# The last feed-forward layer: row norms and quantisation moved from VectorE to GpSimd, and the rounding merged into a column eviction fed by f32 transposes

**Profiler page.** How to read it: one execution, slowest core, us unless ns; L and a number is a source line. 1 busy time by engine, 2 the same in 40 slices (tenths; PEclk the granted TensorE clock), 3 DMA queues, 4 the chain that set the end, 5 groups by cost and what they waited for, 6 DMA issues and landing times.

```text
span 678.7 us, 14223 instructions
## 1 busy us (share of the span) xinstructions
PE 554.8 (82%) x5262; PEld 341.4 (50%) x5262; DVE 432.6 (64%) x1173; ACT 329.0 (48%) x567; POOL 137.6 (20%) x187
## 2 busy tenths in 40 slices
PE   4876999887897995659997999799982689995686
PEld 3753555575662222236664655566761256663133
DVE  5755899757573658558886263254445578996775
ACT  3663776635434551437774222122210367774787
POOL 3455111111010001600001017023232302221110
PEclk9996999959766998759999699899995779996556
DMA  6399820003399000479103801341107573000001
GB/s 174 80 285 308 171 56 2 3 0 100 100 221 214 1 0 0 109 145 163 57 28 114 286 9 55 67 86 44 44 28 162 113 138 58 29 2 1 0 16 47
DMA packets 46195, 59.71 MB, mean 88 GB/s; under 512 B 9041, under 2 KB 37073, under 8 KB 43825
## 3 DMA queue, kind: packets, MB, share of 16 engines
q1 hardware_dynamic: 42000, 48.03, 29.7%
q0 software_dynamic: 3168, 10.38, 6.0%
q10 hardware_dynamic: 960, 0.40, 0.2%
HBM read 38.91 MB, written 19.88 MB: 87 GB/s over the span
## 4 chain that ended last, share of the span: by engine, by line
PE 51%; DVE 23%; issue 12%; ACT 6%; DMA 4%; POOL 2%; SPq 1%; POOLq 0%; DVEq 0%; ACTq 0%
DVE negm L719 6%; PE chain_ps L693 6%; PE score_ps L655 4%; PE prob_ps L675 3%; PE chain_ps L1776 3%; PE score_ps L1761 3%; PE prob_ps L1762 3%; PE chain_ps L714 3%; PE prob_ps L1497 2%; PE prob_ps L680 2%; PE prob_ps L467 2%; POOL rows_dram L1904 2%; PE chain_ps L709 2%; PE prob_ps L665 2%; DVE xn L1043 2%
## 5 line engine op out<-in xcount | busy, mean ns | idle before, releaser
L719 DVE TENSOR_REDUCE negm<-score_ps 128x8 f32<-128x1024 f32 x96 | 117.4, 1223 | 31.2 <-PE score_ps L655 29.6
L807 ACT ACTIVATE probs<-prob_ps 128x1024 f32<-128x1024 f32 x96 | 95.0, 1023 | 3.4 <-PE prob_ps L680 2.4
L1022 POOL TENSOR_TENSOR rstd<-vareps,neg_half 128x4 f32<-128x4 f32 x24 | 24.9, 1035 | 228.2 <-DVE vareps L776 228.2
L693 PE MATMUL chain_ps<-probs,v_in 128*18 128x128 f32 x1536 | 63.2, 281 | 2.0 <-issue 1.4
L801 ACT ACTIVATE maxrows<-prob_ps 128x512 bf16<-128x512 bf16 x48 | 28.7, 597 | 41.7 <-PE prob_ps L665 41.7
L693 PEld LDWEIGHTS chain_ps<-probs,v_in 128*18 128x18 f32 x1536 | 34.6, 99 | 16.6 <-issue 8.9
L1809 ACT ACTIVATE tws<-score_ps 128x512 f32<-128x512 f32 x23 | 13.7, 597 | 58.1 <-PE prob_ps L1762 58.1
L1840 DVE TENSOR_TENSOR tws<-tws,prob_ps 128x512 f32<-128x512 f32 x23 | 15.8, 689 | 37.4 <-ACT tws L1809 37.4
L675 PE MATMUL prob_ps<-maxrows,selb 48*128 48x512 bf16 x192 | 38.8, 401 | 0.0
L1909 POOL DMA_INDIRECT y_dram<-yo,xr x23 | 22.0, 957 | 65.7 <-DVE yo L1852 65.7
L795 ACT ACTIVATE attT<-chain_ps 128x128 f32<-128x128 f32 x48 | 13.3, 277 | 44.1 <-PE chain_ps L709 44.1
(11 more groups left out here) (352 smaller groups left out, 1309.4 us busy)
## 6 DMA issues: line engine op xcount, KB each, us to landing
qk_parts<-parts SPq DMA_DIRECT2D x48, 192.0 KB, 5.1
wmoe<-qk_parts SPq DMA_DIRECT2D x48, 128.0 KB, 5.4
wmoe<-in_L_ffn_W SPq DMA_DIRECT2D x24, 256.0 KB, 6.1
v_rows<-wmoe SPq DMA_DIRECT2D x12, 432.0 KB, 5.6
v_in<-v_rows SPq DMA_DIRECT2D x12, 432.0 KB, 3.3
wmoe<-qk_parts POOLq DMA_DIRECT2D x24, 128.0 KB, 7.2
k_own<-qk_parts SPq DMA_DIRECT2D x24, 128.0 KB, 4.8
k_own<-qk_parts POOLq DMA_DIRECT2D x12, 128.0 KB, 5.9
```

Source lines behind the costliest of these rows:

```text
L693: mm = pe.matmul(chain_of(n)[OW * j:OW * j + 18, pair * P:(pair + 1) * P], w, probs[:, pair, half * 512 + j * P:half * 512 + (j + 1) * P], ...
L719: dve.tensor_reduce(negm[:, n % 2, pair, :], score_ps[:].rearrange("p f (h k) -> p (f h) k", h=GH), AX.X, ALU.max, negate=True).then_inc(s ...
L807: act.activation(probs[:, pair, :], prob_ps[pair][:].rearrange("p f n -> p (f n)"), ACT.Exp, scale=float(1 / np.sqrt(HD))).then_inc(s_exp, 1)
L1022: pool.tensor_tensor(rstd[:, cs], vareps[:, cs], neg_half[:, 0:CB], ALU.pow).then_inc(s_rstd, 1)
```

**Old kernel.**

| what | value |
|---|---|
| median time of three runs | 686.38 us |
| profiled execution: its own time, its span | 680.67 us, 678.7 us |
| TensorE, VectorE, ScalarE, GpSimd busy, share of the span | 82%, 64%, 48%, 20% |
| last update of attention (VectorE, line 760) starts | 622.65 us |
| first gelu (ScalarE, line 2072) starts | 625.58 us |
| last update of the result (VectorE, line 1977) starts | 675.63 us |
| granted TensorE clock, 612 to 629 us; 629 to 664 us; 664 to 679 us | 0.63; 0.50; 0.61 |
| one GpSimd power of 128x4; one GpSimd add of 128x512 (line 2121) | 1.13 us; 1.28 us |
| chunk maximum on VectorE (line 1934), 128x512 | 0.69 us |
| line 733 on VectorE, 128x16: alone; beside the GpSimd add | 0.22 us; 0.92 us |

**Computes.**

```python
x = x + _L3_xattn_ref(_layernorm(x), ctx_1024, ctx_1024, ...)   # 16 heads of 8
x = x + _L3_ffn_ref(_layernorm(x), w1, b1, w2, b2)

def rmsnorm(x):
    return x * rsqrt(mean(x * x, axis=-1, keepdims=True) + 1e-5)
def act_quant(x):
    scale = 127.0 / clip(max(abs(x), axis=-1, keepdims=True), 1e-05)
    return clip(round(x * scale), -128.0, 127.0) / scale
def weight_quant(w):                                            # to -1, 0, 1
    scale = 1.0 / clip(mean(abs(w)), 1e-05)
    return clip(round(w * scale), -1.0, 1.0) / scale
def bitlinear(x, w, b):
    return einsum('bsd,fd->bsf', act_quant(rmsnorm(x)), weight_quant(w)) + b
h = gelu(bitlinear(x, w1, b1))                                  # 128 -> 512
return bitlinear(h, w2, b2)                                     # 512 -> 128
```

**Modification.** Rows of the last feed-forward layer are normed and quantised by GpSimd. It does this for chunks 0 and 1 within the last attention, where VectorE keeps only their maxima and scales (at i = 7, 8, 11 and 12), and TensorE transposes both chunks ahead of the last batch's output projection. GpSimd norms chunk 2 within the attention too, and does the quantisation of chunk 2 and all of chunk 3 behind it. ScalarE's rounding pass is gone: TensorE transposes the f32 rows that VectorE quantised, and the column eviction subtracts MAGIC while it writes bf16. ScalarE touches the Gelu function once behind the last exponential. The lag is five steps and not six, and the last chunk's scales and stores are made in two groups of two tiles. The diff, cut to its core:

```diff
+                if l == 2 and i == B - 1:
+                    act.activation(table[:], eps6[:], ACT.Gelu)
...
+                    if c < 2:
+                        bit_pool_rows(pool, c)
+                        bit_pool_residual(pool, c)
+                        bit_pool_quant(pool, c)
+                    if c == 2:
+                        bit_pool_rows(pool, c)
...
-        BIT_LAG = CB + 2
+        BIT_LAG = CB + 1
         BIT_STEPS = B + BIT_LAG + 2
+        BIT_GROUPS = ((0, CB), (CB, CB), (2 * CB, CB), (3 * CB, CB // 2), (3 * CB + CB // 2, CB // 2))
+
+        def bit_rows(c):
+
+            return xn[:, c] if c < 2 else ctx_in[:, c - 2]
...
-            def rows_norm(c):
-                dve.wait_ge(s_brs, c + 1)
-                dve.wait_ge(s_tr, past(tjob(st, c) - 2))
-                xc = xn[:, c % 2]
-                for k in range(CB):
-                    b = c * CB + k
-                    ins = dve.tensor_scalar(xc[:, k, :], x_sb[:, b, :], mv[:, b, 0:1], rs1[:, b:b + 1],
-                                            ALU.subtract, ALU.mult)
-                ch.step(ins)
-                ch.step(dve.tensor_reduce(bq[:, c, 0], xc, AX.X, ALU.max, apply_absolute_value=True))
-
-            def rows_quant(c):
-
-                u, q, xc = c % 2, bq[:, c], xn[:, c % 2]
-                ch.step(scale_pair(q, bsc[:, 2:3]))
-                for k in range(CB):
-                    ins = dve.tensor_scalar(xc[:, k, :], xc[:, k, :], q[:, 1, k:k + 1], MAGIC, ALU.mult, ALU.add)
-                ins.then_inc(s_xn, 1)
-                rec, rest = brec[:, 0], brec[:, 1]
-                ch.step(dve.reciprocal(rec, q[:, 2]))
-                dve.wait_ge(s_brt, max(c - 1, 0))
-                ch.step(dve.tensor_copy(rp[:, u, :, 0:3], rec.unsqueeze(2).broadcast_to([P, CB, 3])))
-                ch.step(dve.tensor_tensor(rest, rec, rp[:, u, :, 0], ALU.subtract))
-                ch.step(dve.tensor_copy(rp[:, u, :, 3:5], rest.unsqueeze(2).broadcast_to([P, CB, 2])))
-                dve.tensor_tensor(rp[:, u, :, 5], rest, rp[:, u, :, 3], ALU.subtract).then_inc(s_brp, 1)
...
+            def rows_peak(c):
+                dve.wait_ge(s_brn, c + 1)
+                ch.step(dve.tensor_reduce(bq[:, c, 0], bit_rows(c), AX.X, ALU.max, apply_absolute_value=True))
+
+            def rows_scale(c):
+                ch.step(scale_pair(bq[:, c], slice(0, CB), bsc[:, 2:3]))
+                dve.reciprocal(brec[:, c, 0], bq[:, c, 2]).then_inc(s_bsc, 1)
...
             def first(i):
-                if i == B - 1:
-                    rows_norm(0)
-                    rows_quant(0)
+                for c in range(2):
+                    if i == c * CB + CB + 3:
+                        rows_peak(c)
+                    if i == c * CB + 2 * CB:
+                        rows_scale(c)
 
             def steps():
-                rows_norm(1)
-                rows_quant(1)
+                rows_peak(2)
+                rows_scale(2)
+                ends = [at + n - 1 for at, n in BIT_GROUPS]
+                quants = [at for at, n in BIT_GROUPS]
                 for i in range(BIT_STEPS + 1):
-                    c, k = i // CB, i % CB
                     if i < B:
                         ins = peak(i)
-                        if k == CB - 1:
+                        if i in ends:
                             ch.step(ins)
-                            squares(c)
-                    if k == 0 and 0 < c <= NC:
-                        scales(c - 1)
-                    if 0 <= i - BIT_LAG + 1 < B:
-                        quant(i - BIT_LAG + 1)
-                    if 0 < c < NC - 1 and k == 1:
-                        rows_norm(c + 1)
-                    if 0 < c < NC - 1 and k == 2:
-                        rows_quant(c + 1)
+                            squares(ends.index(i))
+                    n = i - BIT_LAG + 1
+                    if n in quants:
+                        scales(quants.index(n))
+                    if 0 <= n < B:
+                        quant(n)
+                    if i == CB:
+                        rows_peak(3)
+                    if i == CB + 1:
+                        rows_scale(3)
...
+        def bit_columns_pe(pe, c):
+            t = tjob(ST_BIT, c)
+            pe.wait_ge(s_xn, past(t - NC))
+            pe.wait_ge(s_xT, past(t - 2))
+            if c > 2:
+                pe.wait_ge(s_brr, c)
+            for k in range(CB):
+                mm = pe.transpose(bank[c % 2][:, k * P:(k + 1) * P], bit_rows(c)[:, k, :], ident)
+            mm.then_inc(s_tr, 1)
+
+        def bit_first_columns_pe(pe):
+            for c in range(2):
+                bit_columns_pe(pe, c)
...
             def transposes(n):
                 v = n % 2
-                pe.wait_ge(s_bqb, past(n))
+                pe.wait_ge(s_bq, past(n))
                 pe.wait_ge(s_bt, past(n - 2))
-                o = bank[4 + v][:, 0:FF // 2].bitcast(BF16)
+                hk = hg[:, n // CB % 2, n % CB, :]
                 for f in range(FK):
-                    mm = pe.transpose(o[:, f * P:(f + 1) * P], hq[:, v, f * P:(f + 1) * P], identb[:])
+                    mm = pe.transpose(bank[4 + v][:, f * P:(f + 1) * P], hk[:, f * P:(f + 1) * P], ident)
                 mm.then_inc(s_btp, 1)
...
-            def rounded(n):
-
-                act.wait_ge(s_bq, past(n))
-                act.wait_ge(s_btp, past(n - 2))
-                act.activation(hq[:, n % 2, :], hg[:, n // CB % 2, n % CB, :], ACT.Copy, bias=-MAGIC).then_inc(s_bqb, 1)
-
             def columns(n):
                 act.wait_ge(s_btp, past(n))
-                act.activation(hqT[:, n % 2, :], bank[4 + n % 2][:, 0:FF // 2].bitcast(BF16), ACT.Copy).then_inc(s_bt, 1)
+                act.activation(hqT[:, n % 2, :], bank[4 + n % 2][:], ACT.Copy, bias=-MAGIC).then_inc(s_bt, 1)
...
+        def bit_pool_rows(pool, c):
+            pool.wait_ge(s_brs, c + 1)
+            for k in range(CB):
+                b = c * CB + k
+                ins = pool.tensor_scalar(bit_rows(c)[:, k, :], x_sb[:, b, :], mv[:, b, 0:1], rs1[:, b:b + 1],
+                                         ALU.subtract, ALU.mult)
+            ins.then_inc(s_brn, 1)
+
+        def bit_pool_residual(pool, c):
+            xs = slice(c * CB, (c + 1) * CB)
             if c == 0:
                 pool.wait_ge(s_av, past(2 * (2 * B + CB - 1) + 1))
-            xs = slice(c * CB, (c + 1) * CB)
             pool.wait_ge(s_xup, past(upd(ST_ATT[2], c * CB + CB - 1)))
             pool.tensor_tensor(xall[:, xs, :], x_sb[:, xs, :], over(b2row[:], CB), ALU.add).then_inc(s_bx2, 1)
 
+        def bit_pool_quant(pool, c):
+
+            u, xc = c % 2, bit_rows(c)
+            rec, rest = brec[:, c, 0], brec[:, c, 1]
+            pool.wait_ge(s_bsc, c + 1)
+            for k in range(CB):
+                ins = pool.tensor_scalar(xc[:, k, :], xc[:, k, :], bq[:, c, 1, k:k + 1], MAGIC, ALU.mult, ALU.add)
+            ins.then_inc(s_xn, 1)
+
+            def step(ins, k):
+                ins.then_inc(s_brq, 1)
+                pool.wait_ge(s_brq, 3 * c + k)
+            pool.wait_ge(s_brt, max(c - 1, 0))
+            step(pool.tensor_copy(rp[:, u, :, 0:3], rec.unsqueeze(2).broadcast_to([P, CB, 3])), 1)
+            step(pool.tensor_tensor(rest, rec, rp[:, u, :, 0], ALU.subtract), 2)
+            step(pool.tensor_copy(rp[:, u, :, 3:5], rest.unsqueeze(2).broadcast_to([P, CB, 2])), 3)
+            pool.tensor_tensor(rp[:, u, :, 5], rest, rp[:, u, :, 3], ALU.subtract).then_inc(s_brp, 1)
+
         def bit_pool(pool):
-            for c in range(NC):
-                q = bq[:, c]
-                pool.wait_ge(s_bms, past(c))
-                pool.tensor_tensor(q[:, 6], q[:, 5], neg_half[:, 0:CB], ALU.pow).then_inc(s_bpw, 1)
+            def power(g):
+                c, ks = group(g)
+                pool.wait_ge(s_bms, past(g))
+                pool.tensor_tensor(bq[:, c, 6, ks], bq[:, c, 5, ks], neg_half[:, ks], ALU.pow).then_inc(s_bpw, 1)
+            bit_pool_quant(pool, 2)
+            bit_pool_rows(pool, 3)
+            bit_pool_residual(pool, 2)
+            power(0)
+            bit_pool_quant(pool, 3)
+            bit_pool_residual(pool, 3)
+            for g in range(1, len(BIT_GROUPS)):
+                power(g)
...
-            attention_dve(dve, ch, 2, bit_rows)
+            bit_beside, bit_steps = bit_dve(dve, ch)
+            attention_dve(dve, ch, 2, bit_beside)
...
-            attention_pe(pe, 2)
+            attention_pe(pe, 2, None, bit_first_columns_pe)
```

More of the change, by code:

```diff
@@ L297, in build_program @@
         bq = sb("bq", [P, NC, 8, CB])
-        brec = sb("brec", [P, 2, CB])
+        brec = sb("brec", [P, NC, 2, CB])
+        table = sb("table", [P, 1])
         rp = sb("rp", [P, 2, CB, 32], BF16)
@@ L305, in build_program @@
         free = free[:, 2 * CB * FF:].bitcast(BF16)
-        xqT, hq, hqT = (free[:, k * 2 * CW:(k + 1) * 2 * CW].rearrange("p (u n) -> p u n", u=2) for k in range(3))
```

(90 more changed lines are left out.)

**Outcome.** Run time went down by 2.8%.

The kernel after took 666.52 us (median of five runs, 664.15 to 672.14) against 686.43 us before: ratio 0.9723, 95% interval 0.9685 to 0.9762. In a second set of runs, on another chip, the unchanged kernel after took 671.35 us against 687.44 us: ratio 0.9775, interval 0.9731 to 0.982. So it is faster by 16 to 20 us. Here and in the experiments some runs fell in a slower state; the medians count them, the ratios and intervals leave them out.

The account below looks back on a forecast made before the run. TensorE and VectorE together were taken to bound the last attention, ScalarE the feed-forward layer. Gains of 23 us less 11 us of losses make 12 us off 686.43 us: 674 us predicted, from 665 to 683.

Parts of the forecast that it names:

- the attention: Last attention: 4.2 us of VectorE row work removed, against about 3, 1 and 1 us added; forecast -0.8 us net.
- the way into the layer: Start of the feed-forward layer: gelu 1 follows about 1.3 us behind gelu 0, worth near 4 us.
- the later columns less the late power: Feed-forward layer: perhaps 3 us gained on waits for columns, less quant 0 about 3 us late; forecast 0.
- the merged rounding less TensorE's clock: Feed-forward tiles: 9.9 us of ScalarE rounding removed, less 3 us of loss for TensorE's clock; forecast 6.9 us.
- the two groups: Last chunk of the feed-forward layer: two groups shorten the drain by about 2 us.
- The attention's tail: End of the last attention: VectorE's work on chunk 0's rows ahead of the last two batches goes, 4.2 us.
- Waits for later columns: Feed-forward layer, behind the first gelus: shorter waits for columns give perhaps 3 us.
- What is added to the attention: Loss: about 3 us of VectorE maxima and scales, 1 us waiting beside GpSimd, 1 us for columns before the last projection.
- The rounding pass: ScalarE, feed-forward layer: 0.62 us removed in each of 16 tiles, 9.9 us.
- The late first power: GpSimd, between last update and the stage's first power: some 10 us of serial work makes quant 0 about 3 us late.
- My way to the other side: TensorE stays at 1.2 GHz, GpSimd's row work is twice the estimate: 688 us; slower by over 0.5% got chance 0.05.
- TensorE's clock: Feed-forward layer: a never-resting TensorE should regain the high clock for part of the stage; 3 us of loss taken.

**Why the prediction was right, and which of its terms were not.**

The forecast was 674 us, 12 us below before, with a range of 665 to 683 us. The kernel took 666.5 us, and 671.4 us in a second set, so direction and range held; the gain was larger, 15.6 us by the traces and 16 to 20 us by the measured times. The traces explain 15.6 us; why the first set of runs showed 4 us more is open.

That the range held was in part luck. Measured gains against the forecast, both net of their losses: the attention 3.5 us (forecast -0.8), the way into the layer 5.1 (4), the later columns less the late power 3.1 (0), the merged rounding less TensorE's clock 3.8 (6.9), the two groups 0.1 (2). Three terms were 8.5 us too low together, two were 5.0 us too high, and the errors largely cancelled.

**Main cause.** The rows of the last feed-forward layer were taken out of VectorE's way: in the attention, GpSimd norms and quantises chunks 0 and 1, and behind it VectorE has no rows to norm or quantise. The traces are compared over the stretch from GpSimd's first power for chunk 0 of the last layer, still within the attention, to the end of the last update of the result, called the marker. It fell from 104.6 to 89.0 us. With this part alone (the rounding pass put back) it fell to 92.8 us: 11.8 of 15.6 us. The early Gelu touch and the two groups were in that kernel too. The merged rounding gave the other 3.8 us on top, and 2.5 us when it was made alone. Of the 11.8 us, 4.2 are owed to GpSimd doing chunks 0 and 1: with their norms and quantisations back on VectorE at the same early places the marker was 93.2 and not 89.0 us. The other 7.6 us (an estimate, if the parts add) come from the early place and from the rest of the row work.

**The attention's tail (forecast 4.2 us): right.** Before, VectorE did chunk 0's rows between the last batches. From the update of batch 13 to that of batch 15 it took 9.90 us before and 5.81 us after, 4.1 us less.

**The way into the layer (forecast near 4 us): slightly low.** The first gelu comes 1.40 us behind the last update of attention and not 2.93, with the table loaded ahead, and gelu 1 follows it by 1.51 us and not 5.11: 5.1 us together. Two things besides chunk 1's place are in it. Before, the load of the Gelu table, 1.28 us, stood right ahead of gelu 0; no run separates what moving it gave. And a VectorE cast on the way to gelu 1 took 1.25 us beside GpSimd's add, where the same cast for chunk 0 took 0.18 us, and TensorE waited 0.88 us for what followed from it. These rows are the timelines of ScalarE, VectorE, GpSimd and TensorE in the kernel before:

```profile
624.29 1.28 ACT L2072 ACT_TABLE_LOAD   x1
625.58 0.69 ACT L2072 ACTIVATE wmoe<-prob_ps,bq 128x512 f32<-128x512 f32 x1
...
627.47 1.25 DVE L1946 CAST rp<-brec 128x12 bf16<-128x12 f32 x1
...
627.42 1.27 POOL L2121 TENSOR_TENSOR xall<-x_sb,b2row 128x512 f32<-128x512 f32 x1
...
629.40 0.29 PE L2020 MATMUL prob_ps<-identb,rp 128*128 128x128 bf16 x1 [0.88 <-DVE rp L1949]
```

**Waits for later columns (forecast 3 us): low, as far as can be told.** With the rounding pass put back, gelu 1 to gelu 15 fell by 3.1 us although GpSimd's late power was in it. In the full kernel that power costs 2.6 us, by the run that moves it forward. If it cost as much without the merge, which was not run, the columns gave 5 to 6 us, an estimate.

**What is added to the attention (forecast 3 + 1 + 1 us of loss): the term that was most wrong.** VectorE's maxima and scales take 1.43 us per chunk by their rows (0.67 + 0.17 + 0.18 + 0.23 + 0.18), but from the first power to the update of batch 13 it took 42.00 us after against 41.39 before, 0.6 us more for both chunks together. The steps from batch 4 to 5, 8 to 9 and 12 to 13 even got shorter, by 0.4, 0.4 and 0.3 us. Before, line 733 waited beside GpSimd's residual add (0.92 us against 0.22). After, the collision at the first such place is a cast of 0.52 us against 0.20:

```profile
582.47 0.21 DVE L735 TENSOR_TENSOR mpad<-negm,mpad 128x16 bf16<-128x16 f32 x1
582.74 1.23 DVE L721 TENSOR_REDUCE negm<-score_ps 128x8 f32<-128x1024 f32 x1
...
586.28 0.52 DVE L730 CAST mpad<-negm 128x16 bf16<-128x16 f32 x1
...
586.97 0.67 DVE L1947 TENSOR_REDUCE bq<-xn 128x4 f32<-128x512 f32 x1
...
590.98 0.20 DVE L730 CAST mpad<-negm 128x16 bf16<-128x16 f32 x1
591.10 0.29 DVE L767 BATCH_NORM_STATS2 stats_all<-x_sb 128x6 f32<-128x128 f32 x1
591.31 0.22 DVE L735 TENSOR_TENSOR mpad<-negm,mpad 128x16 bf16<-128x16 f32 x1
```

These lines are VectorE's timeline in the kernel after. By the Trainium skill, page "SBUF — State Buffer", section "Who interferes with whom", a VectorE instruction with two SBUF inputs, or a copy or cast in a two-port mode, is blocked by a GpSimd instruction that holds the pair of ports they share, while a reduction is not. The rows agree in part. The two-input operation (line 733 before) and the cast (line 730 after, until GpSimd's add ended) stretched beside GpSimd's add; in which mode the cast ran, no row says. The maximum at 582.74 us, beside GpSimd's norm, took 1.23 us against 1.22 in other batches, but it reads PSUM. The two-input operation at 582.47 us did not stretch, 0.21 us, although GpSimd's norm had begun at 582.34 us and reads SBUF; the two later norms in the attention show the same. The eight transposes ahead of the last output projection cost nothing: from batch 14's update to batch 15's it took 2.37 us after, with them, and 2.82 us before, without. VectorE has little slack, though: when it did the norms and quantisations of chunks 0 and 1 itself, at the same early places, the attention took 4.2 us longer for 4.0 us of work.

**The rounding pass (forecast 9.9 us, less 3 us for TensorE's clock): mis-sized.** I took ScalarE's 0.62 us in each of 16 tiles for the saving. My own estimate for TensorE at clock 0.50, 2.5 us per tile with f32 transposes, was right (2.43 measured), and it is more than the 2.34 us per tile before, so at that clock nothing was to be gained in the tiles; 3 us of loss was too little for that. On top of the row work the merged rounding gave 1.5 us between gelu 1 and gelu 15 and 2.4 us behind gelu 15. ScalarE's pace does fall, from 2.34 to 1.82 us per tile, wherever TensorE runs at clock 1.00. At 0.50, TensorE takes over at 2.4 us per tile, and the tiles of the kernel after during which the clock changed took 2.1 to 2.2 us. Made alone, the merge left TensorE busy 17.07 of 18.00 us at 0.50. What it gained behind gelu 15 has three parts that no run separates: the pass gone, the lag of five steps and not six, and a granted clock of 0.98 there, where the kernel before had 0.61.

**Two groups in the last chunk (forecast 2 us): nothing measurable.** With the groups but with the rounding pass put back, gelu 15 to the end of the last update took 11.13 us against 11.25 before; with the merge it took 8.76 us with the groups and 8.82 without.

**The late first power (forecast 3 us of loss): right.** The layer's first power on GpSimd waited behind chunk 2's quantisation, chunk 3's norm and a residual add. Put ahead of the norm, it made tile 0's quantisation 4.1 us earlier and the marker 2.6 us shorter. The norm ahead of it takes GpSimd 0.79 us per 128x128 tile; VectorE did four in 1.11 us. Tile 0's quantisation started 12.16 us behind gelu 0 before and 12.09 us behind it after (637.74 and 640.22 us), so up to there the late power used up all that the early gelu 1 had given:

```profile
637.74 0.48 DVE L1971 TENSOR_SCALAR wmoe<-wmoe,bq 128x512 f32<-128x512 f32 x1
...
640.22 0.49 DVE L1974 TENSOR_SCALAR wmoe<-wmoe,bq 128x512 f32<-128x512 f32 x1
```

The first row is from VectorE's timeline before, the second from the one after.

**My way to the other side (688 us: TensorE stays at 1.2 GHz, and GpSimd's row work is twice my estimate) failed** on both halves. TensorE had clock 1.00 in parts of the layer, and in the kernel with the rounding pass put back, where it was at 0.50 from 640 us on, the marker was still 11.8 us shorter than before. GpSimd's norm was slow, but in the attention GpSimd had the time: between 600 and 615 us it was busy 7.24 of 15.00 us. From the last update of attention to the layer's first power it took 11.5 us (626.73 to 638.26), against my estimate of some 10.

**TensorE's clock** rose in the kernel after, as I had hoped, but I cannot say by which rule. In the kernel after it rose near 645 us, when TensorE had worked without a gap since 640.76 us, and fell and rose again between 651 and 655 us. With the merge alone, TensorE worked almost without a gap on the same operations from 650.03 to 660.2 us at 0.50. The Trainium skill, page "TensorE: Matmul & The Clock Gate", section "Part 4: PE-mode transpose", says that transposes do not count as work of the array in the same way, so that the high clock does not engage for them. The merge-alone run would fit that, 17.07 of 18.00 us busy at 0.50. But the kernel after had 1.00 for tiles with the same transposes, and four of them took 0.66 us there against 1.05 us at the low clock, so transposes in the mix do not keep the clock down by themselves, and there the measurement decides. No run has transposes alone. Filling TensorE's gaps with unread matmuls brought the clock to 0.85 over 10 us and brought one chunk's tiles to 1.82 us each, but the total did not move (102.05 against 102.16 us from first power to last update): VectorE still owed chunk 3's rows, and the next gelu came 6.39 us later.

**What to carry to other kernels.**

When work is taken off an engine, ask at once which engine is next and at what clock: 9.9 us of removed ScalarE time were worth 2.5 us alone and 3.8 us with the rows gone, because TensorE stood close behind. A slow engine may still be the right one for work that has time: GpSimd's norm takes nearly three times VectorE's time and saves 4.2 us inside the attention, but the same norm ahead of a short instruction that others wait for cost 2.6 us. Where the layers ahead vary by several microseconds, compare traces from a common event just ahead of the change.

**What the runs showed of the hardware that I had not expected.**

GpSimd took 0.79 us for the norm of a 128x128 f32 tile (subtract and multiply, both per row) but 0.35 us for the quantisation of the same size (four in 1.41 us); VectorE took 0.28 and 0.22 us (four in 1.11 and in 0.87 us). The granted clock depended on more than how busy TensorE was: 0.50 over 18 us in which it was busy 17.07 us, and 1.00 over 6 us in which it was busy 4.62 us. A VectorE cast of 128x12 took 1.25 us beside GpSimd's 128x512 add and 0.18 us otherwise, while a two-input operation of 128x16 that started 0.1 us into GpSimd's norm took 0.21 us, as alone.
